# Gathering the source rows once per sorted column, in laps through a column buffer

### Which function is being tuned?

```python
h = (x_flat @ W_gat).reshape(M, HEADS, NUM_EXPERTS)
loops = jnp.arange(M, dtype=edge_index.dtype)
src = jnp.concatenate([edge_index[0], loops])
dst = jnp.concatenate([edge_index[1], loops])
a_src = (h * att_src).sum(-1)
a_dst = (h * att_dst).sum(-1)
e = jax.nn.leaky_relu(a_src[src] + a_dst[dst], negative_slope=0.2)
e_max = jax.ops.segment_max(e, dst, num_segments=M)
ee = jnp.exp(e - e_max[dst])
denom = jax.ops.segment_sum(ee, dst, num_segments=M)
alpha = ee / (denom[dst] + 1e-16)
msg = h[src] * alpha[:, :, None]
agg = jax.ops.segment_sum(msg, dst, num_segments=M).reshape(M, HEADS * NUM_EXPERTS) + b_gat
```

### What was edited?

A column buffer of 64 columns, with a copy of its first eight behind its end, takes the place of the staging buffers. GpSimd goes through the sorted columns in laps of 64, in four batches of 16, gathers each column once, loads the indices itself in halves of a lap, and issues the copy of the first eight columns. Before it overwrites a batch it waits until SyncE has made a number of copies that VectorE works out in the setup. SyncE copies each group's nine columns from wherever they lie in the column buffer into a ring of two slots. The number of laps is worked out from where the last block begins.

```diff
-RING = 8
+RING = 2
+LAP, BATCH = 64, 16
+NBATCH = LAP // BATCH
+WRAP = GT - 1
+NEEDS = 280
...
+        columns = sb("columns", [P, LAP + WRAP, PW])
...
-        stage = spare[0][:, 3768:3768 + 2 * GT * PW].rearrange("p (h o k w) -> p h o k w", h=2, o=1, k=GT)
-        gidx = sb("gidx", [P, 2, GT], U32)
+        gidx = spare[0][:, 3768:3768 + LAP].bitcast(U32)
...
-            def column(it, h):
-                return sp.value_load(pair_col[0:1, bass.ds(it, 1)], min_val=0, max_val=COLS + PAD - PT) + h * GT
-
-            def load_sources(it, h):
-                sp.dma_start(gidx[:, h, :], sorted_src[:, bass.ds(column(it, h), GT)]).then_inc(gidx_in[h], 16)
-
-            for h in range(2):
-                load_sources(0, h)
-            sp.sem_inc(stage_freed, 2)
+            sp.sem_inc(copied, 1)
             for stored in (xrow_out, meta_out):
                 sp.sem_inc(stored, 16)
             sp.wait_ge(dummy_made, 2)
             for b in range(DUMMIES):
                 sp.dma_start(xrows[b], dummy).then_inc(dummies_out, 16)
             turns = sp.value_load(gstart[0:1, NB + 1:NB + 2], min_val=1, max_val=NP - 1)
+            sp.wait_ge(stream_ready, 1)
             with sp.Fori(0, turns) as it:
                 for h in range(2):
-                    slot = (it % (RING // 2)) * 2 + h
-                    wait(gathered[h], 16 * GT * (it + 1))
-                    load_sources(it + 1, h)
+                    col = sp.value_load(pair_col[0:1, bass.ds(it, 1)], min_val=0, max_val=COLS + PAD - PT) + h * GT
+                    batches = (col + (GT + BATCH - 1)) >> (BATCH.bit_length() - 1)
                     wait(ring_freed, it * 2 + h + 1)
-                    sp.dma_start(ring[:, bass.ds(slot, 1), :, :], stage[:, h, :, :, :]).then_inc(ring_out, 16)
-                    sp.dma_start(ring_dst[:, bass.ds(slot, 1), :], sorted_dst[:, bass.ds(column(it, h), GT)].unsqueeze(1)).then_inc(ring_out, 16)
+                    for b in range(NBATCH):
+                        wait(gathered[b], ((batches + (NBATCH - 1 - b)) >> 2) * (16 * (BATCH - WRAP if b == 0 else BATCH)) + 16)
+                    wait(mirrored, ((col + WRAP) >> (LAP.bit_length() - 1)) * 16 + 16)
+                    sp.dma_start(ring[:, h, :, :], columns[:, bass.ds(col % LAP, GT), :]).then_inc(ring_out, 16)
+                    sp.dma_start(ring_dst[:, h, :], sorted_dst[:, bass.ds(col, GT)]).then_inc(ring_out, 16)
                     wait(ring_out, 64 * it + 32 * (h + 1))
                     sp.sem_inc(ring_filled, 1)
-                    sp.sem_inc(stage_freed, 1)
-            for h in range(2):
-                wait(gidx_in[h], 16 * turns + 16)
+                sp.sem_inc(copied, 1)
...
-            pool.wait_ge(pairs_ready, 1)
+            pool.wait_ge(stream_ready, 1)
             pool.memset(dummy, -1.0).then_inc(dummy_made, 1)
             pool.wait_ge(dummy_made, 1)
             pool.memset(dummy[:, P + 1:P + 2], 3.0 * M).then_inc(dummy_made, 1)
             pool.wait_ge(rows_out, 16)
-            turns = pool.value_load(gstart[0:1, NB + 1:NB + 2], min_val=1, max_val=NP - 1)
-            with pool.Fori(0, turns) as it:
-                for h in range(2):
-                    pool.wait_ge(gidx_in[h], 16 * (it + 1))
+            def load_indices(u, half):
+                pool.dma_start(gidx[:, half * (LAP // 2):(half + 1) * (LAP // 2)],
+                               sorted_src[:, bass.ds((u % (COLS // LAP)) * LAP + half * (LAP // 2), LAP // 2)]).then_inc(gidx_in[half], 16)
+
+            def landed(b, laps):
+                pool.wait_ge(gathered[b], laps * (16 * (BATCH - WRAP if b == 0 else BATCH)) + 16)
+                pool.sem_inc(passed, 1)
+
+            for b in range(NBATCH):
+                pool.dma_start(gidx[:, b * BATCH:(b + 1) * BATCH], sorted_src[:, b * BATCH:(b + 1) * BATCH]).then_inc(gathered[b], 16)
+            laps = pool.value_load(gstart[0:1, NB + 2:NB + 3], min_val=1, max_val=COLS // LAP + 1)
+            with pool.Fori(0, laps) as u:
+                for b in range(NBATCH):
+                    needed = pool.value_load(copies_needed[0:1, bass.ds(u * NBATCH + b, 1)], min_val=1, max_val=NP)
+                    pool.wait_ge(copied, needed)
                     pool.sem_inc(passed, 1)
-                    pool.wait_ge(stage_freed, it * 2 + h + 1)
-                    pool.sem_inc(passed, 1)
-                    for k in range(GT):
+                    landed(b, u)
+                    if b == 1:
+                        for other in (2, 3):
+                            landed(other, u)
+                        load_indices(u, 1)
+                    if b == 2:
+                        pool.wait_ge(gidx_in[1], u * 16 + 16)
+                        pool.sem_inc(passed, 1)
+                    if b == 3:
+                        for other in (0, 1):
+                            landed(other, u + 1)
+                        load_indices(u + 1, 0)
+                    for k in range(b * BATCH, (b + 1) * BATCH):
                         pool.indirect_dma_start(
-                            out=stage[:, h, 0, k, :], out_offset=None, in_=node_rows,
-                            in_offset=bass.IndirectOffsetOnAxis(ap=gidx[:, h, k:k + 1], axis=0),
-                        ).then_inc(gathered[h], 16)
+                            out=columns[:, k, :], out_offset=None, in_=node_rows,
+                            in_offset=bass.IndirectOffsetOnAxis(ap=gidx[:, k:k + 1], axis=0),
+                        ).then_inc(heads_gathered if k < WRAP else gathered[b], 16)
+                    if b == 0:
+                        pool.wait_ge(heads_gathered, u * (16 * WRAP) + 16 * WRAP)
+                        pool.sem_inc(passed, 1)
+                        pool.dma_start(columns[:, LAP:LAP + WRAP, :], columns[:, 0:WRAP, :]).then_inc(mirrored, 16)
+                pool.wait_ge(gidx_in[0], u * 16 + 16)
+                pool.sem_inc(passed, 1)
...
+            laps_i = gstart[0:1, NB + 2:NB + 3]
+            do(setup, vec.scalar_tensor_tensor(by_diag[0:1, 0:1], size_col[0:1, NB - 1:NB], float(PT), start_col[0:1, NB - 1:NB], ALU.mult, ALU.add))
+            do(setup, vec.tensor_scalar(laps_i, by_diag[0:1, 0:1], float(LAP - 1), None, op0=ALU.add))
+            do(setup, vec.tensor_single_scalar(laps_i, laps_i, LAP.bit_length() - 1, op=ALU.arith_shift_right))
...
+            for s in range(3):
+                do(setup, vec.tensor_scalar(is_below, col_of, low_dst[:, s:s + 1], None, op0=ALU.is_lt))
+                do(setup, vec.tensor_reduce(low_dst[:, Q + s:Q + s + 1], is_below, AX, ALU.add))
+                ins = vec.tensor_scalar(copies_diag[:, s * P:(s + 1) * P], ident[:, :], low_dst[:, Q + s:Q + s + 1], None, op0=ALU.mult)
+                if s < 2:
+                    setup.count(ins)
+                else:
+                    ins.then_inc(reduced_dst, 1)
+            vec.wait_ge(pair_sums, 3)
+            vec.tensor_scalar(copies_needed, pR[64:65, 0:3, :].rearrange("p a b -> p (a b)")[:, 0:NEEDS], 1.0, None, op0=ALU.add).then_inc(stream_ready, 1)
+            vec.wait_ge(stream_ready, 1)
```

More of the change, by code:

```diff
@@ L201, in program @@
         at_or_after = [spare[1][:, lo:lo + NP] for lo in (COLS // 2, COLS // 2 + NP)]
+        copies_diag, is_below, col_of = (spare[1][:, lo:hi] for lo, hi in ((2048, 2048 + 3 * P), (2048 + T, 2048 + T + NP), (2048 + T + NP, 2048 + T + 2 * NP)))
         pidx = sb("pidx", [P, 1], I32)
@@ L205, in program @@
         tabs = sb("tabs", [P, NP], I32)
+        copies_needed = tabs[64:65, NTAB:NTAB + NEEDS]
+        assert NTAB + NEEDS <= NP and NBATCH * (COLS // LAP + 1) <= NEEDS
         pair_col, pair_blk, tile_expert = tabs[0:1, :], tabs[32:33, :], tabs[64:65, 0:NTAB]
@@ L208, in program @@
         pair_base = sb("pair_base", [P, NP])
-        gstart = sb("gstart", [1, NB + 2], I32)
+        gstart = sb("gstart", [1, NB + 3], I32)
         bst = sb("bst", [P, Q, 6])
@@ L289, in program @@
         in_tile = sb("in_tile", [P, Q])
-        ringf = ring[:, :, :, :].rearrange("p a k w -> p (a k w)")
+        ringf = columns[:, :, :].rearrange("p k w -> p (k w)")
         xin = [ringf[:, h * Q * ROW:(h + 1) * Q * ROW].rearrange("p (q w) -> p q w", q=Q) for h in range(2)]
@@ L362, in program @@
         gidx_in = [sem("gidx_in0"), sem("gidx_in1")]
-        gathered = [sem("gathered0"), sem("gathered1")]
+        gathered = [sem(f"gathered{b}") for b in range(NBATCH)]
+        heads_gathered = sem("heads_gathered")
+        mirrored = sem("mirrored")
+        copied = sem("copied")
+        stream_ready = sem("stream_ready")
         ring_out = sem("ring_out")
@@ L366, in program @@
         ring_freed = sem("ring_freed")
-        stage_freed = sem("stage_freed")
         y_in = sem("y_in")
@@ L1062, in _ @@
             pe.matmul(pR[:, 4:4 + NP // P, :], ones[:, :], at_or_after[1], start=True, stop=True).then_inc(pair_sums, 1)
+            pe.wait_ge(reduced_dst, TURN + 3)
```

(9 more changed lines are left out.)

### What does the profiler show before the change?

The page is one execution under the profiler, slowest core; times in us unless marked ns, Lnnn a source line. Parts: engine busy times, 40 slices in busy tenths (PEclk is TensorE's granted clock), DMA queues, the critical chain, the costliest instruction groups (busy, mean ns, idle before and its releaser), DMA issues.

```text
span 5566.5 us, 109850 instructions
## 1 busy us (share of the span) xinstructions
PE 4214.7 (76%) x26352; PEld 2972.1 (53%) x26416; DVE 3548.0 (64%) x9805; ACT 2176.8 (39%) x4483; POOL 2915.5 (52%) x2874
## 2 busy tenths in 40 slices
PE   1767777776437788888888888888888887159993
PEld 1545555554225565656656565656656564137772
DVE  8888888887444676767666767776676764102223
ACT  1555555555202343434343343434343344024441
POOL 0000000000177777777777777777777767755552
PEclk8888888887656677777777777777777777579996
DMA  3010010000533433343334433433343332244447
GB/s 114 31 36 31 29 37 29 31 29 35 96 56 59 68 63 60 69 64 68 63 69 63 68 62 66 66 61 69 63 69 63 68 59 82 80 122 138 139 141 229
DMA packets 503237, 395.76 MB, mean 71 GB/s; under 512 B 176382, under 2 KB 404494, under 8 KB 502174
## 3 DMA queue, kind: packets, MB, share of 16 engines
q0 software_dynamic: 91136, 67.31, 12.7%
q1 hardware_dynamic: 273630, 184.58, 11.8%
q10 hardware_dynamic: 137920, 137.36, 9.1%
HBM read 263.68 MB, written 96.50 MB: 65 GB/s over the span
## 4 chain that ended last, share of the span: by engine, by line
POOL 32%; PE 22%; issue 18%; DVE 12%; DMA 10%; ACT 3%; SPq 3%; POOLq 0%; DVEq 0%; ACTq 0%
POOL spare L629 29%; DMA spare<-node_rows,gidx 5%; PE p L1325 5%; DVE spare L1366 4%; POOL xslot L638 3%; PE pS L973 3%; DMA ring_dst<-sorted_dst 2%; PE psG L1318 2%; PE pS L1318 2%; PE p L985 2%; DMA gidx<-sorted_src 1%; SPq L499 1%; PE p L949 1%; PE p L1010 1%; ACT big L748 1%
## 5 line engine op out<-in xcount | busy, mean ns | idle before, releaser
L629 POOL DMA_INDIRECT spare<-node_rows,gidx x2304 | 2369.8, 1029 | 709.3 <-issue 679.8
L1366 DVE TENSOR_TENSOR spare<-spare 128x2048 f32<-128x2048 f32 (+1 forms) x442 | 749.0, 1745 | 34.1 <-ACT spare L673 27.2
L614 POOL PARTITION_ALL_REDUCE gmall<-gmx x1 | 2.3, 2309 | 1413.7 <-DVE gmx L1553 1413.7
L649 POOL DMA_INDIRECT yrows<-big,small x288 | 282.8, 982 | 272.4 <-DVE sm L1891 200.1
L1077 PE MATMUL psG<-dm,words 128*128 x6939 | 302.2, 169 | 159.4 <-DVE words L1638 80.4
L1094 PE MATMUL p<-spare,Og 128*128 x2304 | 377.8, 212 | 52.3 <-DVE spare L1710 23.9
L665 ACT ACTIVATE spare<-p 128x512 f32<-128x512 f32 x256 | 153.0, 598 | 631.2 <-PE p L1136 594.1
L1077 PEld LDWEIGHTS psG<-dm,words 128*128 (+1 forms) x6939 | 274.7, 100 | 216.5 <-issue 197.1
L1141 PEld LDWEIGHTS p<-vext,spare 128*128 128x128 f32 x2048 | 344.8, 260 | 67.3 <-issue 66.9
L1141 PE MATMUL p<-vext,spare 128*128 128x17 f32 x2048 | 343.5, 314 | 36.0 <-issue 31.3
L1633 DVE SCALAR_TENSOR_TENSOR Og<-ring_dst,pair_base,iota_rel 128x1152 bf16 x256 | 363.2, 1419 | 0.3 <-issue 0.3
(11 more groups left out here) (424 smaller groups left out, 8878.5 us busy)
## 6 DMA issues: line engine op xcount, KB each, us to landing
spare<-dst_line ACTq DMA_DIRECT2D x259, 288.0 KB
spare<-in_m_W SPq DMA_DIRECT2D x148, 256.0 KB, 3.4
spare<-node_rows,gidx POOLq DMA_INDIRECT x2304
expert_rows<-yb SPq DMA_DIRECT2D x32, 1024.0 KB, 4.3
yb<-expert_rows ACTq DMA_DIRECT2D x32, 1024.0 KB
ring<-spare SPq DMA_DIRECT2D x256, 126.0 KB
ring<-xslot SPq DMA_DIRECT2D x74, 264.0 KB, 3.3
spare<-yrows SPq DMA_DIRECT2D x32, 512.0 KB, 8.5
```

The lines of the kernel that those rows point to most:

```text
L629: pool.indirect_dma_start(out=stage[:, h, 0, k, :], out_offset=None, in_=node_rows, in_offset=bass.IndirectOffsetOnAxis(ap=gidx[:, h, k:k ...
L649: pool.indirect_dma_start(out=yrows, out_offset=bass.IndirectOffsetOnAxis(ap=dest[h][:, q:q + 1], axis=0), in_=yst[h][:, q, :], in_offset= ...
L1366: m = vec.tensor_tensor(y[o], x[0], x[1], op)
```

### How fast was the old version?

| what | value |
|---|---|
| median of 3 runs | 5567.76 us (5567.73 to 5572.86) |
| the profiled execution: its own time, its span | 5568.21 us, 5566.5 us |
| busy PE, PEld, DVE, ACT, POOL (share of the span) | 76%, 53%, 64%, 39%, 52% |
| first gather to last gather (starts) | 1500.0 to 4571.7 us |
| granted TensorE clock, mean of the span | 0.766 |

### Faster or slower?

About level: a run takes 0.28% more time than it did.

The changed kernel takes 5584.04 us (median of 8 runs, 5575.38 to 5588.58) against 5567.74 us (8 runs, 5554.81 to 5580.19) of the kernel before: a ratio of 1.0028, with a 95% interval of 1.0019 to 1.0037. It is slower by about 16 us, although GpSimd issues 256 gathers fewer. The profiled executions have spans of 5566.5 and 5582.3 us.

The account below looks back on a forecast made before the run. The prediction took GpSimd's gather issue, 12.0 us a group, to set the edge stage's pace. Its terms, -239 + 123 + 20 + 10 = -86 us, gave about 5482 us, between 5400 and 5590 us.

Parts of the forecast that it names:

- The step that failed: VectorE's group-opening multiplication in the edge stage: 430.7 us idle (1.7 a group) read as room, about 10.3 us a group without data waits.
- -239 us of gathers: GpSimd in the edge stage: 192 gathers removed (2304 to 2112, 33 laps), each at 944 ns plus 0.30 us.
- +123 us of added transfers: GpSimd: three plain transfers a lap, 99 in all, each priced like a gather.
- +20 us of waits: GpSimd's added waits and register loads: should mostly hide, 20 us allowed.
- +10 us of setup: Setup before the edge stage: some small VectorE operations and a TensorE round trip, about 10 us.
- The excess of the gathers' mean over their median: GpSimd's gathers: 196 us in all, taken to stay after the change.
- surplus gathers: End of the gathers, before the scatters: up to 48 gathers nobody needs, already counted in the 2112.
- The strongest way to end slower: Edge stage: two-slot ring and 16-column batches expose copy latency to VectorE; 12.3 us a group, about 5645 us; slower overall 0.19.

### Why was the prediction wrong?

The forecast was 5482 us, faster by 86 us; the changed kernel took 5584 us, slower by 16.

**The main cause.** The gathers did not bound the steady state alone: the work of VectorE, TensorE and ScalarE on the blocks itself takes about 96 us for a chunk of eight groups, the same as the gathers then took (12.0 us a group). With the old structure left as it was and one column in nine no longer gathered, so that 256 gathers were gone, a steady chunk (the mean of chunks 7 to 30 of 32) took 95.88 us instead of 96.02; with three in nine no longer gathered, 96.54 us. Taking gathers away shortens in the main only the first four chunks, where the later stages are not all running yet: by 33 us with one in nine gone, and by 23 us in the changed kernel. There that gain was given back: the first group starts 16.5 us later, from the fifth chunk to the last group the changed kernel loses 20.5 us more, and 2.2 us behind it. That makes its profiled execution 15.8 us longer.

**The step that failed.** The prediction read the 430.7 us of idle time before VectorE's multiplication that opens a group, 1.7 us a group, as a wait for data, and concluded that the blocks could go at 10.3 us a group. Most of it is a fixed cost of the chain: in the steady part 0.7 to 1.2 us lie before nearly every opening multiplication, and in turn about 1.6 us and 4.4 to 5.2 us before nearly every first one of a chunk, in every run alike. With a third of the gathers left out, and GpSimd held up by SyncE for 942.5 us, 324.6 us of it remain; over chunks 7 to 30 it went only from 225 to 219 us. Real waiting for data was in the first four chunks, where it fell from 164 to 72 us. SyncE's 1216 us of waiting for gathers in the steady part before were no proof either: that one supplier comes last says nothing of how close behind it the next limit is. Here it stood at the same 96 us a chunk.

**The sum.** The terms were -239 us of gathers, +123 us of added transfers, +20 us of waits and +10 us of setup.
- There were 32 laps, not 33, so 256 gathers went instead of 192. At the prediction's price that is 318 us of issue, and all but 23 us of it bought nothing. The excess of the gathers' mean over their median, which was taken to stay, was 168 us instead of 195.
- The added transfers on GpSimd took 0.59 to 0.60 us each, 57 us for 96, about half of the 123 us allowed. Like the gathers, they are mostly off the chain.
- GpSimd's pauses of more than 0.35 us between its first and its last gather grew from 8 to 251 us, far more than the 20 us allowed, for it now waits for the engines that use the rows. They are mostly off the chain too.
- The setup was sized well: the first gather starts 7.8 us later (1500.02 to 1507.84), 1.4 us of which are already there at GpSimd's last instruction ahead of the new setup. What was left out is the batch. The first copy now waits for sixteen columns and for the copy of the first eight, not for nine columns, and the first group starts 30.3 us after the first gather instead of 21.6. The second group needs the second batch and starts 21.7 us after the first, instead of 11.6.
- No surplus gathers delay the scatters: GpSimd waits 80 us between its last gather and the first scatter, for the last blocks.

**The strongest way to end slower** was named as the copy's latency, exposed by two ring slots and batches of 16 columns, 12.3 us a group. The steady groups did take 12.1 us, but not for that reason: with the old structure, eight of nine columns gathered and two slots, the steady chunks took 95.73 us and the kernel 5522 us, no more than with eight slots (5527 us). The batches were not tried alone; they delay the first groups, but in the steady part of the changed kernel the trace has no wait of SyncE for gathers.

**The slower steady chunks.** Of the 1 us that a steady chunk of the changed kernel is longer, all is accounted for, on balance, by one interval in sixteen, at the turn of the loop over chunks: it takes 15.0 us in the mean instead of 12.9. In ten of twelve such turns TensorE was granted half its clock for several microseconds (0.51 in a window of 4 us, against 1.00 in a short turn), and the same sixteen matmuls took 3.59 us instead of 1.95. That the long turns are those at the low clock is shown; why the changed kernel meets them more often is open, and was not tried. It is not the new structure alone: the old one met ten of twelve with three in nine columns no longer gathered, two with one in nine, and three with all gathered. With the first lap started 6.7 us earlier the kernel still took 5582 us, with a spread of 20 us over its runs, so what the later start costs at the end is not settled.

### What carries over to other kernels?

Idle time ahead of an instruction is slack only if it goes when the supplier is faster. Look at whether it is the same at one place in every turn of a loop; if so, suspect a fixed cost. Before a supplier is rebuilt, leave out a part of its work in the old structure; that costs a few lines and shows about what a rebuild can win (here 39 us for the 256 gathers). Where two limits are nearly equal, lifting one of them leaves little but the start to win, and there a coarser first batch and more setup count against it (here 16.5 us against 23.4).

### What did the runs show of the hardware?

The granted clock of TensorE can be at either of its two levels at the same place in the program, from one turn of a loop to another. In the long turn shown above it read 0.63 and then 0.51 (1.2 GHz) while TensorE was busy for 3.72 and 4.00 of 4 us each, and 1.00 (2.4 GHz) in the following 4 us; in the two windows of the short turn it was 1.00. The Trainium skill says on its page "TensorE: Matmul & The Clock Gate", under "What's actually happening", that "the default state is throttled, and activity releases the throttle". The rise after the busy stretch agrees with that. The fall does not follow from it: from 3237 to 3241 us, just before the long turn's low stretch, the clock was 0.92 and TensorE was busy for 3.87 of 4 us, and from 3241 to 3248 us it was busy for 6.79 of 7 us at 0.51.

A gather that starts on GpSimd while VectorE builds the one-hot rows mostly takes longer. In the changed kernel 246 gathers start so; they take 1.43 us at the median and up to 2.14 us. The 691 that start while VectorE runs nothing take 0.945 us at the median and at most 1.10 us. In one of the longer cases, the first row is VectorE's and the second GpSimd's, from the timeline of the changed kernel:

```profile
3241.65 1.42 DVE L1684 SCALAR_TENSOR_TENSOR Og<-ring_dst,pair_base,iota_rel 128x1152 bf16 x1
...
3242.05 1.84 POOL L653 DMA_INDIRECT columns<-node_rows,spare  x1 [0.30 <-issue]
```

The Trainium skill states on "SBUF — State Buffer", under "Who interferes with whom", that a VectorE instruction with two inputs in SBUF contends with a GpSimd instruction that reads SBUF, and the one-hot instruction reads two tensors there (ring_dst and iota_rel); these times agree, though no run here tried it by itself. In the steady part of the changed kernel it costs nothing, since GpSimd is off the chain there.
